# Scatters without a bound, loaded weights on semaphores of their own, a shared chunk in two halves, the sum in eight parts

## The diff under test

A choice's slot is cut to the last row of the table by a minimum in VectorE's conversion, and the dispatch scatters lose their bound. The first layer's loads come in another order and count on seven semaphores in place of three; VectorE's setup before the first mixing matrices is shorter and partly moved behind them; the first layer's matmuls go through the input half from ScalarE first. Of the last group's third shared chunk, the gate half goes ahead of the first expert's transposes, and two waits before the experts are loosened. The second sum is added, and the output stored, in eight parts.

```diff
...
@@ -363,22 +368,22 @@
         def _(sp):
             sp.sem_inc(s_xp, 2 * UE)
             sp.sem_inc(s_ids2, 2 * UE)
-            sp.dma_start(i_q0[:, :], idq0).then_inc(s_ids, 16)
+            sp.dma_start(i_q0[:, :], idq0).then_inc(s_q, 16)
+            for q in range(BT):
+                sp.dma_start(wall[q * S:(q + 1) * S], w0.rearrange("n c d -> c n d")).then_inc(s_wall, 16)
+            sp.dma_start(x_g[:, :, :], x[0:GT, :].rearrange("(t p) d -> p t d", p=P)).then_inc(s_x, 16)
+            sp.dma_start(fs_s[:, :], fs0).then_inc(s_fs, 16)
             sp.dma_start(i_b0[:, :], idb0.to_broadcast([K3, B])).then_inc(s_ids, 16)
             sp.dma_start(i_b1[:, :], idb1.to_broadcast([K3, B])).then_inc(s_ids, 16)
-            for q in range(BT):
-                sp.dma_start(wall[q * S:(q + 1) * S], w0.rearrange("n c d -> c n d")).then_inc(s_wall, 16)
-            sp.dma_start(fs_s[:, :], fs0).then_inc(s_wall, 16)
-            sp.dma_start(x_g[:, :, :], x[0:GT, :].rearrange("(t p) d -> p t d", p=P)).then_inc(s_x, 16)
-            sp.dma_start(W1s[:, :, :], W1.rearrange("(k p) n -> p k n", p=P)).then_inc(s_w, 16)
-            sp.dma_start(b1s[:, :], b1).then_inc(s_w, 16)
+            sp.dma_start(W1s[:, :, :], W1.rearrange("(k p) n -> p k n", p=P)).then_inc(s_w1, 16)
+            sp.dma_start(b1s[:, :], b1).then_inc(s_w1, 16)
+            sp.dma_start(VTs[:, :, :], VT.rearrange("(k p) n -> p k n", p=P)).then_inc(s_w, 16)
             sp.dma_start(W2s[:, :, :], W2.rearrange("(k p) n -> p k n", p=P)).then_inc(s_w, 16)
             sp.dma_start(b2s[:, :], b2.rearrange("(a n) -> a n", a=1).to_broadcast([P, K0])).then_inc(s_w, 16)
-            sp.dma_start(VTs[:, :, :], VT.rearrange("(k p) n -> p k n", p=P)).then_inc(s_w, 16)
+            sp.dma_start(UTs[:, :, :], UT.rearrange("(k p) n -> p k n", p=P)).then_inc(s_w2, 16)
             sp.dma_start(xT_g[:, :, :], xT[:, 0:GT].rearrange("(k p) n -> p k n", p=P)).then_inc(s_xT, 16)
-            sp.dma_start(UTs[:, :, :], UT.rearrange("(k p) n -> p k n", p=P)).then_inc(s_w, 16)
-            sp.dma_start(cbs[:, :], cb).then_inc(s_w, 16)
-            sp.dma_start(gTs[:, :, :], gT.rearrange("(k p) n -> p k n", p=P)).then_inc(s_w, 16)
+            sp.dma_start(cbs[:, :], cb).then_inc(s_w2, 16)
+            sp.dma_start(gTs[:, :, :], gT.rearrange("(k p) n -> p k n", p=P)).then_inc(s_w2, 16)
 
             def cond_weights(g, t):
                 for q in range(BT):
@@ -386,7 +391,7 @@
                     which = sp.value_load(i_b1[0:1, g * BG + m:g * BG + m + 1], min_val=0, max_val=NS1 - 1)
                     sp.dma_start(cw[:, m, :, :], cW[bass.ds(which, 1), :, :].rearrange("a (k p) n -> p (a k) n", p=P)).then_inc(s_cw[t], 16)
 
-            sp.wait_ge(s_ids, 48)
+            sp.wait_ge(s_ids, 32)
             for t in range(TG):
                 cond_weights(0, t)
             sp.dma_start(sgus[:, :, :, :], sgu.rearrange("(k p) a n -> p k a n", p=P)).then_inc(s_ws, 16)
@@ -447,13 +452,14 @@
             for j in range(2):
 
                 sp.wait_ge(s_land, LAND0 + E + 1 + j)
-                for q in range(G):
-                    sp.dma_start(yin[j][:, q * TG:(q + 1) * TG, :], acc[j][q * GT:(q + 1) * GT, :].rearrange("(t p) d -> p t d", p=P))\
+                n = TG // (j + 1)
+                for q in range(TT // n):
+                    sp.dma_start(yin[j][:, q * n:(q + 1) * n, :], acc[j][q * n * P:(q + 1) * n * P, :].rearrange("(t p) d -> p t d", p=P))\
                       .then_inc(s_yin[j][q], 16)
-            for q in range(G):
+            for q in range(2 * G):
                 sp.wait_ge(s_fin, q + 1)
-                sp.dma_start(out[q * GT:(q + 1) * GT, :].rearrange("(t p) d -> p t d", p=P), base[:, q * TG:(q + 1) * TG, :]).then_inc(s_out, 16)
-            sp.wait_ge(s_out, 16 * G)
+                sp.dma_start(out[q * GT // 2:(q + 1) * GT // 2, :].rearrange("(t p) d -> p t d", p=P), base[:, q * TG // 2:(q + 1) * TG // 2, :]).then_inc(s_out, 16)
+            sp.wait_ge(s_out, 16 * 2 * G)
 
 
         @block.gpsimd
@@ -500,7 +506,7 @@
                 for t in range(TG):
                     for k in range(TOPK):
                         pool.indirect_dma_start(slots_d, bass.IndirectOffsetOnAxis(sli[:, g % 2, k, t:t + 1], 0),
-                                                ctok[:, g % 2, t, :], None, bounds_check=SLOTS - 1, oob_is_err=False)\
+                                                ctok[:, g % 2, t, :], None)\
                             .then_inc(s_scat[g], 16)
 
             pool.wait_ge(s_flags, 3)
@@ -542,7 +548,7 @@
 
             def mixed(g):
                 act.wait_ge(s_mix, 2 * g + 1)
-                act.activation(h0T[:, 0, :], bank[0][:, :], ACT.Copy).then_inc(s_h0, 1)
+                act.activation(h0T[:, 0, :], bank[0][:, :], ACT.Copy).then_inc(s_h0a, 1)
 
             def base_rows(g):
                 for h in range(2):
@@ -640,32 +646,24 @@
 
             def mixed(g):
                 dve.wait_ge(s_mix, 2 * g + 2)
-                v.tensor_copy(h0T[:, 1, :], bank[1][:, :]).then_inc(s_h0, 1)
+                v.tensor_copy(h0T[:, 1, :], bank[1][:, :]).then_inc(s_h0v, 1)
 
             dve.sem_inc(s_yv, 1)
+            v.memset(gath0[:, :, :], 0.0)
+            v.memset(bd[:, 0:TG, :], 0.0)
             v.memset(mc[:, :, :], 0.0)
             v.memset(unused[:, :], 0.0)
             v.memset(ctok[:, :, :, EID + TOPK:RW], 0.0)
-            v.memset(gath0[:, :, :], 0.0)
             v.memset(fs3[:, :], 0.0)
             v.memset(cb3[:, :], 0.0)
-            v.memset(bd[:, :, :], 0.0)
             dve.wait_ge(s_const, 1)
-            v.tensor_copy(iota64[:, :], iota_i[:, :])
-            v.tensor_copy(e_off[:, :], e_off_i[:, :])
             link(v.tensor_copy(pcol[:, :], pcol_i[:, :]))
             v.tensor_scalar(pa[:, :], pcol[0:K3, :], float(QP), float(-QP), ALU.is_ge, ALU.mult)
-            link(v.tensor_scalar(pb[:, :], pcol[0:K3, :], float(2 * QP), float(-QP), ALU.is_ge, ALU.mult))
-            link(v.tensor_tensor(pa[:, :], pa[:, :], pb[:, :], ALU.add))
-            v.tensor_tensor(pm[:, :], pa[:, :], pcol[0:K3, :], ALU.add)
-            dve.wait_ge(s_ids, 48)
-            v.tensor_copy(f_q0[:, :], i_q0[:, :])
-            v.tensor_copy(f_b1[:, :], i_b1[:, :])
-            link(v.tensor_copy(f_b0[:, :], i_b0[:, :]))
-
+            dve.wait_ge(s_q, 16)
+            link(v.tensor_copy(f_q0[:, :], i_q0[:, :]))
             for n in range(NS0):
                 last = v.tensor_scalar(maskq[:, n, :], f_q0[:, :], float(n), None, ALU.is_equal)
-            last = link(v.tensor_scalar(f_b0[:, :], f_b0[:, :], pm[:, 0:1], None, ALU.is_equal))
+            link(last)
 
             def mixing(lo, hi):
 
@@ -680,8 +678,16 @@
                 v.tensor_tensor(bias0[:, lo:hi, :], f_b0[:, lo:hi].unsqueeze(2).to_broadcast([K3, hi - lo, S]),
                                 fs3[:, :].unsqueeze(1).to_broadcast([K3, hi - lo, S]), ALU.mult).then_inc(s_bias0, 1)
 
-            dve.wait_ge(s_wall, 16 * (BT + 1))
+            dve.wait_ge(s_wall, 16 * BT)
             mixing(0, TG)
+            dve.wait_ge(s_ids, 32)
+            v.tensor_copy(f_b0[:, :], i_b0[:, :])
+            v.tensor_copy(f_b1[:, :], i_b1[:, :])
+            link(v.tensor_scalar(pb[:, :], pcol[0:K3, :], float(2 * QP), float(-QP), ALU.is_ge, ALU.mult))
+            link(v.tensor_tensor(pa[:, :], pa[:, :], pb[:, :], ALU.add))
+            link(v.tensor_tensor(pm[:, :], pa[:, :], pcol[0:K3, :], ALU.add))
+            v.tensor_scalar(f_b0[:, :], f_b0[:, :], pm[:, 0:1], None, ALU.is_equal)
+            dve.wait_ge(s_fs, 16)
             link(v.tensor_copy(fs3[0:NS0, :], fs_s[:, :]))
             link(v.tensor_tensor(fsr[:, :], fs_s[:, :], fs3[0:NS0, :], ALU.subtract))
             link(v.tensor_copy(fs3[QP:QP + NS0, :], fsr[:, :]))
@@ -689,11 +695,14 @@
             link(v.tensor_tensor(fsr[:, :], fsr[:, :], fs_s[:, :], ALU.subtract))
             link(v.tensor_copy(fs3[2 * QP:2 * QP + NS0, :], fsr[:, :]))
             biases(0, BG)
+            v.memset(bd[:, TG:TT, :], 0.0)
             mixed(0)
+            v.tensor_copy(iota64[:, :], iota_i[:, :])
+            link(v.tensor_copy(e_off[:, :], e_off_i[:, :]))
             mixing(TG, TT)
 
             def cond_bias():
-                dve.wait_ge(s_w, 16 * 8)
+                dve.wait_ge(s_w2, 48)
                 link(v.tensor_copy(cb3[0:NS1, :], cbs[:, :]))
                 link(v.tensor_tensor(cbr[:, :], cbs[:, :], cb3[0:NS1, :], ALU.subtract))
                 link(v.tensor_copy(cb3[QP:QP + NS1, :], cbr[:, :]))
@@ -718,7 +727,7 @@
 
             def slots_summed(g):
                 link(v.reduce_sum(slf[:, :, :], OH[:, :, :].rearrange("p k (t e) -> p k t e", e=E), AX.X))
-                v.tensor_copy(sli[:, g % 2, :, :], slf[:, :, :]).then_inc(s_pair, 1)
+                v.tensor_scalar(sli[:, g % 2, :, :], slf[:, :, :], float(E1 * SPACED - 1), None, ALU.min).then_inc(s_pair, 1)
 
             def choice_weights(g):
```

(58 more changed lines are left out.)

## What the kernel has to compute

```python
# first layer: x [64, 32, 256], one of 8 mixing matrices (32 x 32) and biases per batch row
h0 = einsum('bct,bcd->bdt', x, w[subjects]) + bias[subjects][:, :, None]
h = relu(h0 @ W1 + b1)
alpha = softmax(h @ W2 + b2)                    # 8 mixture weights
vx = einsum('krd,bsd->bskr', V, h0)             # r = 64
x = x + einsum('bsk,bskd->bsd', alpha, einsum('kdr,bskr->bskd', U, vx))
# second layer: one of 16 matrices (256 x 256) per batch row
c = einsum('bsi,bio->bso', x, W[id]) + b[id][:, None, :]
scores = softmax(c @ gate_w.T)                  # 64 experts
topk_w, topk_idx = top_k(scores, 6)             # normalized to a sum of 1
# every expert takes at most C = 384 tokens; choices past that are dropped
eo = silu(buf @ w_gate.T) * (buf @ w_up.T) @ w_down.T     # F = 176
y = scatter_add(eo * weight)
x = x + y + silu(c @ sh_gate.T) * (c @ sh_up.T) @ sh_down.T   # shared expert, 352 wide
```

## Baseline

| | |
|---|---|
| time, median of 3 executions (lowest, highest) | 631.03 us (629.61, 632.78) |
| the profiled execution's own time | 628.14 us |
| its span | 626.4 us |
| granted TensorE clock, mean over the span | 0.899 of full speed |
| PE busy | 511.6 us (82%) |
| DVE busy | 297.6 us (48%) |
| POOL (GpSimd) busy | 297.1 us (47%) |
| ACT busy | 185.2 us (30%) |

### One profiled run, no edit

The page is one execution under the profiler, slowest core; times in us unless marked ns, Lnnn a source line. Parts: engine busy times, 40 slices in busy tenths (PEclk is TensorE's granted clock), DMA queues, the critical chain, the costliest instruction groups (busy, mean ns, idle before and its releaser), DMA issues.

```text
span 626.4 us, 10689 instructions
## 1 busy us (share of the span) xinstructions
PE 511.6 (82%) x2505; PEld 371.1 (59%) x2505; DVE 297.6 (48%) x829; ACT 185.2 (30%) x398; POOL 297.1 (47%) x249
## 2 busy tenths in 40 slices
PE   3999835973797289509899999999999999999940
PEld 2455305430642056205588889889988889888930
DVE  6748302820381058002254556566556565565525
ACT  1213101200120021000143445455546555454510
POOL 4010571067007702740025767666676564787860
PEclk9999965995698569959999999999999999999985
DMA  6879655345635201793068999999989999776569
GB/s 189 254 260 360 189 192 157 95 126 173 180 110 175 110 1 51 259 343 101 0 169 194 222 231 236 238 248 254 266 208 258 264 240 234 159 126 111 56 132 314
DMA packets 88187, 117.22 MB, mean 187 GB/s; under 512 B 14464, under 2 KB 74288, under 8 KB 88112
## 3 DMA queue, kind: packets, MB, share of 16 engines
q1 hardware_dynamic: 56288, 59.28, 31.4%
q0 software_dynamic: 21840, 30.18, 23.7%
q10 hardware_dynamic: 9984, 26.74, 14.0%
HBM read 78.88 MB, written 39.16 MB: 188 GB/s over the span
## 4 chain that ended last, share of the span: by engine, by line
PE 70%; another core or an unknown queue 17%; DMA 3%; issue 3%; DVE 3%; SPq 1%; ACT 1%; POOLq 0%; POOL 0%; ACTq 0%
PE bank L1145 23%; PE bank L1171 9%; PE bank L1172 9%; PE bank L1111 5%; PE bank L936 5%; PE bank L1081 4%; PE bank L1002 3%; PE bank L1094 3%; PE bank L965 2%; PE bank L1034 2%; PE bank L1019 1%; PE bank L946 1%; DMA cw<-acc 1%; PE bank L976 1%
## 5 line engine op out<-in xcount | busy, mean ns | idle before, releaser
L502 POOL DMA_INDIRECT slot_rows<-ctok,sli x96 | 94.3, 982 | 140.0 <-DVE sli L721 85.1
L519 POOL DMA_INDIRECT acc<-sil,sids x64 | 97.6, 1525 | 90.8 <-ACT sil L622 54.3
L519 POOL DMA_INDIRECT acc<-OH,sids x63 | 96.1, 1525 | 46.8 <-issue 31.4
L899 DVE TENSOR_TENSOR hh<-sg,bank 48x384 f32<-48x384 f32 x64 | 35.6, 556 | 51.7 <-ACT sg L609 31.7
L1019 PE MATMUL bank<-cw,x1T 128*32 128x256 f32 x256 | 35.1, 418 | 24.5 <-issue 23.5
L776 DVE COPY ctok<-bank 128x256 f32<-128x256 f32 x8 | 3.4, 425 | 89.7 <-remote 86.0
L1081 PE MATMUL bank<-cTs,sgus 128*128 128x512 f32 (+1 forms) x96 | 44.1, 614 | 0.5 <-ACT base L550 0.5
L622 ACT ACTIVATE sil<-bank,wcol 128x256 f32<-128x256 f32 x64 | 29.7, 474 | 50.0 <-PE bank L1172 38.5
L622 ACT ACTIVATE OH<-bank,wcol 128x256 f32<-128x256 f32 x64 | 29.7, 473 | 45.3 <-PE bank L1172 36.4
L607 ACT ACTIVATE sg<-bank 128x384 f32<-128x384 f32 x64 | 31.4, 491 | 37.9 <-PE bank L1145 24.7
L1094 PE MATMUL bank<-sds,hs 128*128 128x256 f32 (+1 forms) x96 | 23.7, 403 | 21.2 <-DVE hs L707 21.2
(11 more groups left out here) (238 smaller groups left out, 991.0 us busy)
## 6 DMA issues: line engine op xcount, KB each, us to landing
cw<-in_cW SPq DMA_DIRECT2D x64, 256.0 KB, 3.2
cw<-slot_rows SPq DMA_DIRECT2D x94, 136.0 KB
cw<-in_wblk ACTq DMA_DIRECT2D x12, 496.0 KB
slot_rows<-blank SPq DMA_DIRECT2D x72, 68.0 KB
acc<-zrow POOLq DMA_DIRECT2D x2, 2048.0 KB
cw<-acc SPq DMA_DIRECT2D x8, 512.0 KB, 6.3
wb<-in_wblk ACTq DMA_DIRECT2D x6, 496.0 KB
bd<-in_wblk ACTq DMA_DIRECT2D x6, 496.0 KB
```

The lines of the kernel that those rows point to most:

```text
L502: pool.indirect_dma_start(slots_d, bass.IndirectOffsetOnAxis(sli[:, g % 2, k, t:t + 1], 0), ctok[:, g % 2, t, :], None, bounds_check=SLOTS ...
L519: pool.indirect_dma_start(acc[u % 2], bass.IndirectOffsetOnAxis(sids[0:rows, u % SR, j:j + 1], 0), yo[u % UE][0:rows, j, :], None, bounds_ ...
```

## Forecast, written ahead of the run

The prediction took the pace of GpSimd's dispatch scatters to bound the token groups, with PE kept busy by the experts behind them. It summed 631 - 4 - 2 - 1.5 - 1 to about 622 us, range 598 to 629.

## Timing with the edit

Change in run time: +1.5%.

The changed kernel takes 640.65 us (median of 10 executions, 638.52 to 642.85) where the kernel before takes 630.99 us (10 executions on the same chip). The ratio is 1.0146, with a 95% interval of 1.0122 to 1.0170: the change costs 9.7 us.

What follows compares the result with a forecast made beforehand.

Steps and rivals of the forecast that it cites:

- Removing the bound leaves count, bytes and order of the scatters alone: Dispatch scatters in the four token groups: losing the bound changes nothing else, adding only a minimum on a 24-column tile.
- The bound costs time in each scatter: 4 us in all.: Dispatch scatters: all 96 pay for the bound, nearly all on the path; 4 us gained, an estimate.
- The first layer starts 2 us earlier.: First layer: starting with ScalarE's half and waiting only for its own weights, with mixing earlier, gains 2 us.
- Half a shared chunk ahead gives 1.5 us.: Before the first expert: half a shared chunk hides most of a 1.62 us wait; 1.5 us with what surrounds it.
- Halved pieces of the last sum give 1 us.: Kernel end: a 1.23 us addition shrinks by about 0.6 us and the last store is smaller; 1 us gained.
- Nothing of this is absorbed later.: Whole kernel: every gain reaches the end, as the dispatch starts earlier by as much.
- The way to the other side: Four dispatches: faster-issued scatters pile up, holding engines 4 us longer in each; about 643 us, chance of slower 0.06.
- the three waits that were named: Chain waits of 23.70, 22.23 and 20.74 us, said to fall while GpSimd dispatches the group before.
- The low end of the range: Dispatch scatters: 598 us for the kernel if each scatter gets 0.25 us shorter.
- the small gains of 4.5 us: Gains besides the scatters: 2 us at the first layer, 1.5 before the first expert, 1 at the end.
- the likeliest sum: Whole kernel: 631 less 4, 2, 1.5 and 1, about 622 us.

## Afterwards

### Why the prediction was wrong

**The main cause.** The change costs 9.7 us because it moves GpSimd's loop over the experts to another place in its program. Each of the 96 dispatch scatters lost its bound, and with it a register move of 29 ns that stood ahead of it, so that the loop lies 96 instructions lower. There the jump back at the end of a round holds GpSimd's program up for 2.5 to 4.7 us in place of 0.24 to 0.27, seven times, and the loop is fetched again all the time: 59 fetches of 8 KB on the second instruction queue in place of 25, and 43 in place of 9 from 360 to 600 us alone. In that stretch ScalarE and VectorE wait 49.6 us in place of 4.9 for GpSimd's note that earlier added rows have landed, and PE is idle for 8.3 us in place of 1.1. With one instruction that does nothing ahead of each scatter, and still no bound, the kernel takes 629.99 us and makes 26 fetches. The kernel before takes 645.84 us, with 60 fetches, when it gets nothing but 32 such instructions ahead of the loop, and 631.56 us, with 26, when it gets 128. In all ten kernels that were run the slow jump, the many fetches and the long time come together.

**"Removing the bound leaves count, bytes and order of the scatters alone", so it can only help.** This is the step that failed. It holds for the data, not for the program: the instruction stream was never looked at, though the profile before shows the 96 moves and the queue with its 25 fetches. The loop over the experts, where PE is busy all the time in the kernel before, was taken to stay as it was; it lost 12.3 us between the second expert's start and the last scatter.

**The bound costs time in each scatter: 4 us in all.** Right in kind, half in size: 980 ns became 960, which is 1.9 us for 96, and the last scatter of the last dispatch starts 1.7 us earlier. That this reaches the kernel's time was not seen: with the loop at its old place the changed kernel takes 629.99 us without the bound and 629.27 with it.

**The first layer starts 2 us earlier.** Wrong. The 1.29 us beside its first matmul in the kernel before are the whole idle time of PE there, so that no more than that could come from earlier weights alone. Mixing did start earlier, at 8.54 us in place of 10.28, but the bias rows were now made behind it, together with what had been done before it, from row numbers whose load had been put behind others (VectorE waited 1.77 us for it), and were ready at 13.12 in place of 12.19, so that PE waited 2.56 us for them. The first layer's matmuls start 0.6 us earlier and end 0.5 us later, as their second half waits for VectorE's half of the input, ready at 16.65 in place of 15.72. The next matmuls start at 20.28 in place of 19.82: 0.5 us lost.

**Half a shared chunk ahead gives 1.5 us.** Mostly wrong. The first expert starts 2.5 us earlier, but from the shared expert's first down-projection to the second expert it is 36.7 us (316.40 less 279.67) in place of 37.0 (317.71 less 280.73): 0.25 us are kept.

**Halved pieces of the last sum give 1 us.** Wrong. From the start of the last scatter to the end it is 21.6 us in place of 20.9. The last addition is shorter, 0.69 us in place of 1.23, but it ends 16.6 us behind that scatter's start in place of 16.5, and from there to the end it is 5.0 us in place of 4.5. There are twelve loads to issue in place of eight, and eight stores in place of four; that these take the time was not tested.

**"Nothing of this is absorbed later."** Not shown. In the changed kernel the refetched loop covers it. With the loop at its old place nothing clear of noise is gained: 629.27 us with the bound back and 629.99 us without it, where the kernel before takes 630.07 beside them. Only with 80 idle instructions ahead of the loop does the changed kernel take less, 625.71 us, 5.4 under the kernel before beside it, and the gains that were found in the stages do not add up to that.

**The way to the other side** was named as scatters that pile up and hold the engines longer in each dispatch. The time did end on that side, but not in that way: of the three waits that were named, two are 22.19 and 18.69 us long in place of 22.23 and 20.74, the first is broken into small pieces, and each dispatch is about 0.5 us shorter from its first scatter to its last.

**The low end of the range** was said to be 0.25 us off each scatter. That is 24 us for 96, which with the small gains of 4.5 us gives 602.5 us and not 598: the 4 us of the likeliest sum were counted on top.

**What stays open.** Counted in instructions from the loop's old place, and modulo 128, bad are the places +32, +48 and +64, good are -16 and 0; the rule behind that isn't shown. The loop has 398 instructions in the built program, so with blocks of 128 (an estimate: 128 more changed nothing) it touches four of them in nearly every place, and that it touches five in a bad place can't be the whole rule. The stop behind the jump back is seen in every kernel with a bad place, and so are the late notes: 35 to 63 us of waits for them from 360 to 600 us, against 4 to 7 with a good place. That the stop is the fetch of the loop's start is argued, from the 59 or 60 fetches against 24 to 26. The place 16 lower gives 625.71 us and the old place, with 96 idle instructions between the scatters, 629.99. In the profiled executions 3.1 us of this difference are there before the second expert starts (316.02 against 319.13 us) and 1.4 us in the loop behind it; whether the place does it, or where the idle instructions stand, is open.

### What to carry to other kernels

An instruction taken from straight-line code moves every loop behind it. When a kernel with a hardware loop changes its time for no reason that its data path shows, compare the fetches of the instruction queues first, and how long the engine stands still behind the loop's jump back. Then put idle instructions ahead of the loop, in several counts: if some counts below 128 change the time and 128 do not, it is the place. One count is not enough, as the changed kernel was as slow with 16 more (637.86 us) and fast with 80 and with 96 (625.71 and 629.99). Work out a small gain on the critical path of the stage that it is in, and look for what is pushed behind it: bias rows made after the mixing, more issues in the tail.

### What the runs showed of the hardware

- The queue whose fetches change with the place of GpSimd's loop fetches 8,192 bytes at a time. A loop of 398 instructions runs with 9 fetches on this queue in 240 us, or with 41 to 43, by its place. Behind the jump back GpSimd's program stands still for 0.22 to 0.27 us in a good place and for 2.4 to 5.5 us in a bad one, in all seven jumps of five kernels each. In this loop of eight rounds a bad place cost 7.6 to 15.8 us of some 631, by the medians of five kernels. The Trainium skill, Runtime: NRT & Kernel Launch, Instruction fetch mechanics, says that most engines have 32 KiB for instructions, filled as a FIFO in blocks of 16 KiB, and that a taken branch to a target outside the window forces a fetch. The traces agree that it is the taken branch behind which the engine stands still. They differ in the size: this queue fetches 8 KB at a time, and only the other one 16 KB (0.82 MB in 50 fetches). The Trainium skill, Perfetto Trace Analysis, The 4-stage abstract model, gives an instruction 64 bytes, so that a fetch of 8,192 holds 128: by that, 128 more instructions are one whole fetch, and the runs agree: they changed neither fetches (26 for 25) nor time (ratio 1.0010).
- A dispatch scatter of 128 rows takes 980 ns with a bound and 960 without, plus a register move of 29 ns that is hidden in the 0.30 us between two scatters.
- While a dispatch is under way the chain has long waits whose releaser the profile does not know, with the bound or without it: 22.23 and 20.74 us before stand against 22.19 and 18.69 after. What holds the engines there was not looked for.
